# A fifth tile of room for gathered embedding rows, and four of sixteen gathers issued a batch ahead

## The diff under test

`got` has five tile rooms in place of four, and even batches use rooms 0 to 3, odd ones 1 to 4. Room 0 (the first tile of an even batch) or room 4 (the last tile of an odd one) is free while the other kind of batch is being used. POOL issues the four gathers of that tile two batches ahead of the sum just made, after the other twelve gathers of the next batch. The indices have two buffers. VectorE waits for both kinds of gathers. Setup issues the first batch and the second one's ahead tile.

```diff
-                c.idx_b = sb("idx_b", [P, 4, TT], U32, where=two)
-                c.got = sb("got", [P, TT, 4, H], where=two)
-                c.gathered = sem("gathered")
+                c.idx_b = sb("idx_b", [P, 2, 4, TT], U32, where=two)
+                c.got = sb("got", [P, TT + 1, 4, H], where=two)
+                c.ahead_in, c.others_in = sem("ahead_in"), sem("others_in")
...
-def gather_rows(gp, c, t):
-    for k in range(TT):
+AHEAD = [(0,), (TT - 1,)]
+OTHERS = [tuple(range(1, TT)), tuple(range(TT - 1))]
+AHEAD_IN, OTHERS_IN = 16 * 4, 16 * 4 * (TT - 1)
+
+def gather_rows(gp, c, t, odd, tiles, landed):
+    for k in tiles:
         for r, table in enumerate(("L0_txt_word_table", "L0_txt_npi_table", "L0_txt_posi_table", None)):
-            gp.indirect_dma_start(out=c.got[:, k, r, :], out_offset=None, in_=t[table] if table else c.pair_dram,
-                                  in_offset=bass.IndirectOffsetOnAxis(ap=c.idx_b[:, r, k:k + 1], axis=0)
-                                  ).then_inc(c.gathered, 16)
+            gp.indirect_dma_start(out=c.got[:, odd + k, r, :], out_offset=None, in_=t[table] if table else c.pair_dram,
+                                  in_offset=bass.IndirectOffsetOnAxis(ap=c.idx_b[:, odd, r, k:k + 1], axis=0)
+                                  ).then_inc(landed, 16)
...
-            gather_rows(gp, c, t)
+            gather_rows(gp, c, t, 0, AHEAD[0], c.ahead_in)
+            gather_rows(gp, c, t, 0, OTHERS[0], c.others_in)
+            gp.wait_ge(c.ahead_in, AHEAD_IN)
+            gather_rows(gp, c, t, 1, AHEAD[1], c.ahead_in)
...
-            def gathers(b):
-                nc.gpsimd.tensor_copy(c.idx_b[:], c.idx[:, :, bass.ds(b * TT, TT)]).then_inc(gp_done, 1)
-                gp.wait_ge(gp_done, b)
+            def gather_others(b, odd):
                 nc.gpsimd.tensor_tensor(spare_p[:], c.const[:, 0:1], c.const[:, 0:1], ALU.add)
-                gather_rows(gp, c, t)
+                gather_rows(gp, c, t, odd, OTHERS[odd], c.others_in)
+
+            def gather_ahead(b, odd):
+                gp.wait_ge(c.ahead_in, b * AHEAD_IN)
+                nc.gpsimd.tensor_copy(c.idx_b[:, odd], c.idx[:, :, bass.ds(b * TT, TT)]).then_inc(gp_done, 1)
+                gp.wait_ge(gp_done, b - 1)
+                nc.gpsimd.tensor_tensor(spare_p[:], c.const[:, 0:1], c.const[:, 0:1], ALU.add)
+                gather_rows(gp, c, t, odd, AHEAD[odd], c.ahead_in)
...
-            with gp.Fori(0, B - 1) as b:
-                sum_rows(b)
-                gathers(b + 1)
-            sum_rows(B - 1)
+            with gp.Fori(0, B // 2 - 1) as pair:
+                for odd in range(2):
+                    b = 2 * pair + odd
+                    sum_rows(b, odd)
+                    gather_others(b + 1, 1 - odd)
+                    gather_ahead(b + 2, odd)
+            sum_rows(B - 2, 0)
+            gather_others(B - 1, 1)
+            sum_rows(B - 1, 1)
...
             def pair_rows(b):
-                ve_.wait_ge(c.gathered, b * (16 * 4 * TT) + 16 * 4 * TT)
-                nc.vector.tensor_tensor(c.got[:, :, 0:2, :], c.got[:, :, 0:2, :], c.got[:, :, 2:4, :], ALU.add).then_inc(paired, 1)
+                ve_.wait_ge(c.ahead_in, b * AHEAD_IN + AHEAD_IN)
+                ve_.wait_ge(c.others_in, b * OTHERS_IN + OTHERS_IN)
+                rows = c.got[:, bass.ds(b % 2, TT)]
+                nc.vector.tensor_tensor(rows[:, :, 0:2, :], rows[:, :, 0:2, :], rows[:, :, 2:4, :], ALU.add).then_inc(paired, 1)
```

More of the change, by code:

```diff
@@ L328, in _ @@
             gp.wait_ge(dve, SETUP_DVE["pair_rows"])
-            nc.gpsimd.tensor_copy(c.idx_b[:], c.idx[:, :, 0:TT]).then_inc(first_idx, 1)
-            gp.wait_ge(first_idx, 1)
+            for b in range(2):
+                nc.gpsimd.tensor_copy(c.idx_b[:, b], c.idx[:, :, b * TT:b * TT + TT]).then_inc(first_idx, 1)
+            gp.wait_ge(first_idx, 2)
             gp.wait_ge(pairs_stored, 16)
-            gather_rows(gp, c, t)
+            gather_rows(gp, c, t, 0, AHEAD[0], c.ahead_in)
+            gather_rows(gp, c, t, 0, OTHERS[0], c.others_in)
+            gp.wait_ge(c.ahead_in, AHEAD_IN)
+            gather_rows(gp, c, t, 1, AHEAD[1], c.ahead_in)
         @block.tensor
@@ L616, in _, with sum_rows @@
             spare_p = sb("spare", [P, 1])
-            def gathers(b):
-                nc.gpsimd.tensor_copy(c.idx_b[:], c.idx[:, :, bass.ds(b * TT, TT)]).then_inc(gp_done, 1)
-                gp.wait_ge(gp_done, b)
+            def gather_others(b, odd):
                 nc.gpsimd.tensor_tensor(spare_p[:], c.const[:, 0:1], c.const[:, 0:1], ALU.add)
-                gather_rows(gp, c, t)
-            def sum_rows(b):
+                gather_rows(gp, c, t, odd, OTHERS[odd], c.others_in)
[5 more added lines that the diff above has]
+                gather_rows(gp, c, t, odd, AHEAD[odd], c.ahead_in)
+            def sum_rows(b, odd):
                 gp.wait_ge(paired, b + 1)
-                nc.gpsimd.tensor_tensor(emb[:], c.got[:, :, 0, :], c.got[:, :, 1, :], ALU.add).then_inc(halfway, 1)
+                rows = c.got[:, odd:odd + TT]
+                nc.gpsimd.tensor_tensor(emb[:], rows[:, :, 0, :], rows[:, :, 1, :], ALU.add).then_inc(halfway, 1)
                 gp.wait_ge(sined, b + 1)
```

## The program it belongs to

```python
word_e = word_table[word_ids]          # 8000 rows
seg_e = seg_table[seg_ids]             # 4
modal_e = modalities_table[modalities_ids]   # 16
npi_e = npi_table[npi_ids]             # 2500
posi_e = posi_table[posi_ids]          # 512
age_e = _time2vec(age_tau, age_w, age_b, age_w0, age_b0)         # sines, last column linear
delay_e = _time2vec(delays_tau, delay_w, delay_b, delay_w0, delay_b0)
emb = word_e + seg_e + posi_e + modal_e + delay_e + age_e + npi_e
emb = _layer_norm(emb, ln_gamma, ln_beta, LN_EPS)
...
h = jnp.concatenate([h, emb], axis=1)
h = h + attention(_layernorm(h))
h = h + soft_experts(_layernorm(h))
```

## Where the time went without the edit

| | |
|---|---|
| median time | 1570.58 us |
| profiled execution: its time, its span | 1569.74 us, 1567.7 us |
| busy: PE, DVE, ACT, POOL | 1265.6, 1000.1, 734.6, 466.7 us |
| gathers: 64 of each of four tables, mean ns of one | word 1030, NPI 1115, position 987, pair table 1070 |
| idle before these gathers, in all | 21.2, 23.2, 22.6, 19.5 us |
| `pair_rows` (L967), first and last start | 66.8, 564.8 us |
| 160 to 200 us: PE, DVE, ACT, POOL busy | 35.55, 33.19, 28.36, 28.93 us of 40 |
| 200 to 240 us: the same, and granted clock | 35.06, 33.14, 24.54, 26.29 us of 40; 0.96 |

### One profiled run, no edit

The page is one execution under the profiler, slowest core; times in us unless marked ns, Lnnn a source line. Parts: engine busy times, 40 slices in busy tenths (PEclk is TensorE's granted clock), DMA queues, the critical chain, the costliest instruction groups (busy, mean ns, idle before and its releaser), DMA issues. The chain is left out here.

```text
span 1567.7 us, 37074 instructions
## 1 busy us (share of the span) xinstructions
PE 1265.6 (81%) x13608; PEld 876.2 (56%) x13608; DVE 1000.1 (64%) x2776; ACT 734.6 (47%) x1566; POOL 466.7 (30%) x528
## 2 busy tenths in 40 slices
PE   5119888989889889799997888888888887667766
PEld 3117666657667667699994544554454444333334
DVE  4847878979788875666654776776677676111115
ACT  2126766757667655445552455455445544211100
POOL 2367767677667640221201111010111100000000
PEclk9558999999999999899997999999999999688888
DMA  5012222222222210000003010010001000399997
GB/s 106 21 41 75 69 82 68 61 72 69 73 79 64 66 47 38 23 23 23 4 23 152 16 32 21 17 31 21 17 17 31 21 17 4 149 422 423 423 423 265
DMA packets 53189, 142.22 MB, mean 91 GB/s; under 512 B 8225, under 2 KB 30150, under 8 KB 48966
## 3 DMA queue, kind: packets, MB, share of 16 engines
q1 hardware_dynamic: 34902, 112.22, 19.0%
q0 software_dynamic: 12288, 25.18, 6.5%
q10 hardware_dynamic: 5920, 3.64, 0.8%
HBM read 118.94 MB, written 22.07 MB: 90 GB/s over the span
## 5 line engine op out<-in xcount | busy, mean ns | idle before, releaser
L701 PE MATMUL psum<-lm_k,lm_ql 128*128 128x64 f32 (+1 forms) x384 | 124.8, 457 | 30.3 <-ACT lm_p L890 30.3
L680 PE MATMUL psum<-lm_hnT,late_room 96*128 96x288 f32 (+1 forms) x384 | 105.4, 419 | 18.4 <-ACT lm_hnT L807 18.4
L701 PEld LDWEIGHTS psum<-lm_k,lm_ql 128*128 128x128 f32 x384 | 70.1, 205 | 84.6 <-issue 84.6
L890 ACT ACTIVATE lm_p<-psum,lm_small 128x576 f32<-128x576 f32 x96 | 70.8, 738 | 74.7 <-DVE lm_small L1012 73.3
L1722 DVE TENSOR_REDUCE at_neg<-psum 128x12 f32<-128x768 f32 (+1 forms) x80 | 76.0, 950 | 25.7 <-PE psum L1436 19.1
L1611 ACT ACTIVATE at_e<-at_e 128x768 f32<-128x768 f32 (+1 forms) x80 | 67.0, 838 | 51.6 <-DVE at_e L1723 51.6
L680 PEld LDWEIGHTS psum<-lm_hnT,late_room 96*128 96x128 f32 x384 | 71.4, 196 | 34.6 <-issue 20.4
L1445 PE MATMUL psum<-const,at_e 128*128 128x128 f32 x480 | 68.9, 280 | 26.3 <-ACT at_p1T L1606 22.3
L1606 ACT ACTIVATE at_p1T<-psum 128x256 f32<-128x256 f32 (+3 forms) x160 | 60.2, 427 | 56.9 <-PE psum L1445 56.5
L1208 PE MATMUL psum<-pi_r,pi_q 64*64 64x80 f32 (+1 forms) x2304 | 83.6, 226 | 3.8 <-DVE pi_r L1260 3.8
L2015 DVE COPY ex_hT<-psum 128x768 f32<-128x768 f32 x16 | 15.3, 957 | 110.7 <-PE psum L1982 110.7
(11 more groups left out here) (293 smaller groups left out, 3199.9 us busy)
## 6 DMA issues: line engine op xcount, KB each, us to landing
ex_w<-in_L_ffn_w SPq DMA_DIRECT2D x32, 2304.0 KB, 17.8
q_rows<-lm_q SPq DMA_DIRECT2D x16, 528.0 KB, 3.2
at_qb<-q_rows SPq DMA_DIRECT2D x16, 528.0 KB, 3.5
attn_rows<-lm_x SPq DMA_DIRECT2D x16, 192.0 KB, 3.4
pi_x_in<-attn_rows SPq DMA_DIRECT2D x16, 192.0 KB, 2.6
out<-h SPq DMA_DIRECT2D x16, 192.0 KB, 2.3
out<-h ACTq DMA_DIRECT2D x16, 192.0 KB, 2.5
router_rows<-at_CT SPq DMA_DIRECT2D x16, 132.0 KB, 2.3
```

The lines of the kernel that those rows point to most:

```text
L680: last = nc.tensor.matmul(ps[:, bank(product), 0:width], c.wT[:, e, lo:lo + P], hnT[:, e, c0:c0 + width], start=(e == 0), stop=(e == 1))
L701: last = nc.tensor.matmul(ps[:, bank(f"sim3_{p}") + c0 // 512, 0:n], ql[:, 2 * p:2 * p + 2, :], src[:, c0:c0 + n], start=True, stop=True)
L890: nc.scalar.activation(p3[:, p % 3, :], src, ACT.Exp, bias=small[:, 3, p:p + 1], accum_out=small[:, 4, p:p + 1]).then_inc(exp3, 1)
```

## On the chip

Change in run time: -2.3%.

The changed kernel takes 1535.18 us (median of 4 runs, 1531.06 to 1536.73) against 1570.74 us for the one before in the same comparison: ratio 0.977, interval 0.9752 to 0.9787, or 35.6 us less. The profiled execution has a span of 1532.6 us against 1567.7.

What follows compares the result with a forecast made beforehand. The prediction took POOL's closed loop of gathers, landing, addition and sum to bound the text-and-landmark stage. Gains of 23, 5 and 3 us less some 7 us gave net 24 us: 1547 us, between 1535 and 1562.

Steps and rivals of the forecast that it cites:

- the closed loop through POOL: Text-and-landmark stage: sixteen gathers, landing, VectorE's addition, POOL's sum; about 33.3 us a turn, shrinking to 29.4 us.
- the slow matmuls: TensorE after gaps: four score matmuls took 2.37 us against 1.19 before; removing the gaps gives back perhaps 5 us.
- the taking back: New waits between TensorE, ScalarE and VectorE in the turns, taking some 7 us of the gain back.
- waits for gathers in the turns: VectorE waiting in seven of twelve turns, 21.0 us together; 1.75 us a turn, 23 us over thirteen turns, removed.
- way in, up to the first addition of the turns: The second batch's gathers issued ahead of the loop, giving 3 us.
- The way to the other side: Ahead gathers stalling before POOL's sum make VectorE wait for it every turn; about 1576 us; slower given 0.04.

## Looking back

### Why the forecast had the right direction and too small a size

**What the gain is.** The kernel took 35.6 us less (1535.18 against 1570.74 us), and the cause is the place of four gathers in POOL's order. POOL's sum, sixteen gathers, the landing of the last and VectorE's addition of the gathered rows formed a closed loop that the one buffer enforced; the additions came 32.84 us apart on average. With four of the gathers moved behind the twelve that the next addition needs, the loop no longer binds, and the additions are 30.42 us apart, which is what VectorE and TensorE need for a turn; thirteen steps of 2.42 us are 31.5 us. With the same rooms and buffers but the four gathers issued first, inside the loop again, the kernel took 1570.46 us, ratio 1.0004 to the kernel before. With the kernel before and four gathers a batch simply left out (it adds old rows in their place) it took 1531.53 us.

**The loop was read rightly.** The forecast said that the closed loop through POOL bound the stage, that POOL idled 3.9 us a turn for landing and addition, and that moving four gathers there would remove VectorE's waits for them. All of it came so: 21.0 us of such waits between 160 and 560 us became none, and POOL's idle time fell to 2.65 us a turn.

**The size failed in two terms: the slow matmuls, put too small, and the taking back, put too large.** The sum was 23 us of waits, 5 us of slow matmuls, 3 us on the way in, less 7 us for new waits between TensorE, ScalarE and VectorE: 24 us net. Measured:

| term | forecast | measured |
|---|---|---|
| waits for gathers in the turns | 23 | 24.6 (eight waits) |
| slow matmuls behind the gaps | 5 | about 12 (seven turns, 1.5 to 2.1 each) |
| way in, up to the first addition of the turns | 3 | 3.8 |
| given back | -7 | about -4.6 (0.38 us a turn, twelve turns) |

These four make 36 us, near the 37.0 found at the last turn; what follows that turn's start gives 1.9 back. The table counts where VectorE's time went, not what each line would bring by itself; that is told below. The largest miss is the second line: the forecast knew that TensorE came back slowly, and put 5 us for all the gaps together, though the one that it had read cost 1.2 us in its first four matmuls alone. In seven of the eight stalled turns TensorE dropped to the lower clock after its gap. In one of them VectorE then waited 0.44, 0.31 and 1.04 us for TensorE's results, where a free turn (one in which VectorE waited for no gathers) has 0.22. From the addition to the next turn's start it was 16.0 to 16.6 us in six of the seven and 14.5 in a free turn; the seventh, the last, took 15.6 against 13.9 in the changed kernel. The eighth stalled turn kept its clock and took 14.5. The next miss is the last line: the 7 us for new waits between the engines had no row behind it either, and no such waits came. What was given back is mostly the 0.32 us that VectorE needs each turn to work out whether the batch is even. Both terms leaned the same way, and the measured time landed at the lower edge of the range.

**The better sum was in the trace of before.** It didn't need to price waits and restarts one by one. Five of the fifteen turns of the kernel before had no stall and took 30.0 to 30.1 us: that is what the other engines need. The additions came every 32.84 us. The difference, thirteen times, is 36 us; less 0.4 us a turn for the new address it is 31, and some 5 us at both ends come on top (these two were measured only with the change made). The forecast took 33.3 us for the old turn, from twelve waits counted in 400 us, and never read a free turn's length.

**Waits and restarts are no separate gains.** With VectorE's addition set 1.4 us later the kernel before took 1569.98 us (ratio 0.9993). In the turns in which TensorE then kept its clock, VectorE waited 1.25 to 1.47 us for the gathers at the next addition, and six such steps were 31.73 to 31.93 us long, not the 30.05 of a free turn. Inside a loop that is a floor, what one turn saves the next one waits. The trace of the kernel before agrees. Six of its thirteen steps from addition to addition ended in a wait of 2.5 to 2.7 us; no slow restart lay in them, and they were 32.7 to 32.9 us long by the loop alone. Two with a pause of POOL's, told of below, were 35.9 and 35.4 us. The other five had a slow restart and ended in no wait; they were 31.6 to 32.2 us long. In those the addition came 2.05 us after the end of POOL's last gather, and the shortest time in which such a last gather was followed by a waiting addition is 1.57 us. So without the restarts these five could have been shorter by at most some 0.5 us each, an estimate from these two numbers: some 2.4 us of the 35.6. The loop's length is not one number: in the six steps one gather took 2.5 us, in four of the five the longest took 1.4 to 1.7.

**The way to the other side stayed shut.** It was feared that the ahead gathers would delay POOL's sum and VectorE's statistics would wait for it. The sum starts 0.1 us after the addition's end in nearly every turn, as before, and the statistics 9.8 us after the addition's start, as in a free turn of before. In one turn the ahead gathers and an odd pause of POOL's made the sum 0.8 us late, and the 2 us of slack behind it took that up. The margin is real but short: with 3.1 us of useless work added to POOL between sum and gathers, the changed kernel took 1563.02 us.

**Irregular pauses were part of the loop's price.** Twice the kernel before shows POOL pausing 4.06 and 3.44 us between two gathers, and the additions were then 35.9 and 35.4 us apart, 5.4 and 4.9 us over the changed kernel's 30.46. The changed kernel has one pause of 2.23 us, and its turn is 30.47 us long like the others. About 10 of the 31.5 us lie in these two steps. What causes the pauses was not tried.

### What to carry to other kernels

- Where buffers close a loop through several engines, its gain is the loop's length less the next limit, times the turns; read the next limit from a turn of the old trace that didn't stall, and don't add up waits. The engine that closes the loop need not be a busy one: POOL was busy 280 us of 400, TensorE 356.
- An engine that idles while it waits for a neighbour can do work for the round after next there, if a part of the buffer is free; a quarter of a batch more room was enough. Which work comes first decides all: the same gathers ahead of the urgent ones brought nothing.
- Slack also swallows irregular pauses; count the odd long turns of the old trace in the gain.

### What the runs showed of the hardware

A gather issued by POOL most often took 0.95 us, but 2.51 us when it began as VectorE's 1.75 us operation on two inputs in SBUF did. The changed kernel, VectorE and POOL:

```profile
306.80 1.75 DVE L981 SCALAR_TENSOR_TENSOR lm_turns<-lm_whole,lm_turns 128x1536 f32<-128x1536 f32 x1
...
306.86 2.51 POOL L263 DMA_INDIRECT got<-in_L_txt_word_table,idx_b  x1 [0.30 <-issue]
```

The gather lasts to 309.37, about 0.8 us past the end of the other. It was so each time: 18 gathers of the two kernels took over 1.6 us, each began while such an operation of VectorE ran, and each ended 0.81 to 0.82 us after it. Sixteen ran into this operation, two into the addition of the gathered rows. With VectorE's addition moved by 2.8 us, a VectorE operation of 0.41 us took 1.94 us beside POOL's addition. Both look like one contention seen from its two sides; that they have one cause was not tried.

POOL's rare pauses fall at the same gather, counted from the first of the run, in kernels of one layout: before the 130th (4.06 us) and the 243rd (3.44 us) of 256 in the kernel before,

```profile
313.24 1.09 POOL L258 DMA_INDIRECT got<-in_L_txt_npi_table,idx_b  x1 [4.06 <-issue]
...
543.77 0.94 POOL L258 DMA_INDIRECT got<-in_L_txt_posi_table,idx_b  x1 [3.44 <-issue]
```

at the same two where only the addition had been moved, by 2.8 us (4.06 and 3.55 us) and by 1.4 us (4.14 and 3.59 us). In the changed kernel the pause came before the 134th (2.23 us), and so it did with the ahead gathers first (2.22 us) and with the useless work on POOL (1.88 us). With twelve gathers a batch it came before the 130th again (4.17 us), though that one fell 47 us later and at another place of its turn, and made the one turn of 33.69 us. Within a layout the pauses follow the count of gathers, and not the time; more is not shown.
